# A graph layer in one kernel: the projection groups, the last chunk's scoring and the opening of the kernel are put in another order

## The edit

The second block's rows are loaded ahead of the weights, and its statistics are worked out ahead of the search for first edges; the first hidden product is split around a search step, and the attention weights' product is put later. In the edge stage, four projection groups (`FIRST`) stand ahead of the first chunk's sum, and the other 56 are spread over the other 40 steps. ScalarE evacuates the first two of them ahead of weighing chunk 0. The wide sums stand behind a step's groups, the second of them three steps after the first. Receivers are gathered ahead of a chunk's senders (except in chunk 0), and the last chunk is scored in two halves, each with its own semaphore. A wait of the sync engine for the last chunk's transfers, ahead of reading back the sums, is left out.

```diff
@@ -287,7 +290,10 @@
 
         def mix_groups(u):
 
-            return range(GROUPS * u // MIX_STEPS, GROUPS * (u + 1) // MIX_STEPS) if u < MIX_STEPS else ()
+            if u == 0:
+                return range(0, FIRST)
+            spread = lambda v: FIRST + (GROUPS - FIRST) * v // (MIX_STEPS - 1)
+            return range(spread(u - 1), spread(u)) if u < MIX_STEPS else ()
 
         in_psum = lambda q: PS_FROM <= q < QC - 2
         sum_bank = lambda q: 5 if PS_FROM - 1 <= q < QC - 1 else 5 + q % 2
@@ -338,11 +344,11 @@
                 sp.dma_start(W_BUFS[i], W[r * 128:r * 128 + 128, :]).then_inc(w_ld[i % 4], 16)
 
             load_rows_of_x(0)
+            load_rows_of_x(1)
             sp.dma_start(wd, W_down.rearrange("(k p) h -> p k h", p=128)).then_inc(ld_wd, 16)
             sp.dma_start(wl, Wl.rearrange("(k p) h -> p k h", p=128)).then_inc(ld_wd, 16)
             sp.dma_start(wr, Wr.rearrange("(k p) h -> p k h", p=128)).then_inc(ld_wd, 16)
             sp.dma_start(att8[:, :], att.rearrange("h d -> (h d)").partition_broadcast(128)).then_inc(ld_wd, 16)
-            load_rows_of_x(1)
             load_rows_of_x(2)
             sp.wait_ge(tab_ready, 1)
             sp.dma_start(edge_tab.rearrange("(p b) w -> p b w", p=PR), tab_sb).then_inc(tab_stored, 16)
@@ -495,13 +500,18 @@
                     pool.wait_ge(sums, q - RING + 1)
                 elif q:
                     pool.wait_ge(w_pe, (9, 14, 16)[q - 1])
+                def receivers():
+                    g.indirect_dma_start(XR[:, r, :], None, xr_tab[:, :], bass.IndirectOffsetOnAxis(nidx[:, q:q + 1], 0)).then_inc(
+                        xl_here[r], 16)
+
+                if q:
+                    receivers()
                 for j in range(G):
-                    g.indirect_dma_start(XL[:, r, j, :], None, xl_tab[:, :],
-                                         bass.IndirectOffsetOnAxis(TAB[:, q, j:j + 1], 0)).then_inc(xl_here[r], 16)
+                    g.indirect_dma_start(XL[:, r, j, :], None, xl_tab[:, :], bass.IndirectOffsetOnAxis(TAB[:, q, j:j + 1], 0)).then_inc(
+                        last_here if q == QC - 1 and j >= HALF else xl_here[r], 16)
                 if q == 0:
                     pool.wait_ge(xr_stored, 32 * NB)
-                g.indirect_dma_start(XR[:, r, :], None, xr_tab[:, :],
-                                     bass.IndirectOffsetOnAxis(nidx[:, q:q + 1], 0)).then_inc(xl_here[r], 16)
+                    receivers()
             pool.wait_ge(g_pe, T)
             pool.wait_ge(mix_pe, GROUPS - 2)
             g.memset(blk[0:PR, 0:1000], 0.0).then_inc(acc_zero, 1)
@@ -706,6 +716,8 @@
                     last = a.activation(nk[:, t:t + 1], ssk[:, t, 0:1], ACT.Sqrt, bias=ssk[:, t, 1:2])
                 last.then_inc(nk_act, 1)
 
+            key(0)
+            key(1)
             weigh(0, 0)
             weigh(1, 1)
             for u in range(QC - 2):
@@ -715,7 +727,7 @@
                 for n in mix_groups(u):
                     if n >= 4 * T:
                         query(n)
-                    elif n % 4 < 2:
+                    elif n % 4 < 2 and u:
                         key(n)
                 if u < 2 * KD:
                     r, h = u // 2, u % 2
@@ -920,43 +932,43 @@
             at.add(v.tensor_copy(rmsw[:, :], ps[3][:, 0:KD]))
             row_stats(0)
             row_factors(0)
+            row_stats(1)
             dve.wait_ge(search_pe, 2)
             for i in range(RK):
                 c = slice(512 * i, min(512 * i + 512, N))
                 last = TT(less[:, c], ps[5 + i][0:PR, 0:c.stop - c.start], nrow[0:PR, c], ALU.is_lt)
             last.then_inc(search_dve, 1)
             at.wait()
+            row_factors(1)
             dve.wait_ge(ld_wd, 64)
             for k in range(KD):
                 last = TS(wd[:, k, :], wd[:, k, :], rmsw[:, k:k + 1], None, ALU.mult)
             last.then_inc(wd_ready, 1)
+
+
+            dve.wait_ge(search_pe, 3)
+            v.memset(ix[:, 2, T:], float(E))
+            v.tensor_copy(ix[:, 2, 0:T], ps[3][0:PR, 0:T]).then_inc(search_dve, 1)
+            dve.wait_ge(search_dve, 2)
+            first = ix[:, 2, 0:T]
+
+            def floor_div(to, a, d, margin, w):
+                at.link(TS(ix[:, w, 0:T], a, 1.0 / d, -margin, ALU.mult, ALU.add))
+                at.link(TS(to, ix[:, w, 0:T], RNE, -RNE, ALU.add, ALU.add))
+
+            floor_div(ix[:, 4, 0:T], first, G, 0.45, 3)
+            at.link(STT(ix[:, 5, 0:T], ix[:, 4, 0:T], -float(G), first, ALU.mult, ALU.add))
+            at.link(TS(ix[:, 5, 0:T], ix[:, 5, 0:T], 0.5, None, ALU.is_gt))
+            dve.wait_ge(search_pe, 4)
+            at.link(TT(ix[:, 6, 0:T], ps[3][0:PR, 16:16 + T], first, ALU.is_gt))
+            TT(ix[:, 7, 0:T], ix[:, 5, 0:T], ix[:, 6, 0:T], ALU.mult).then_inc(search_dve, 1)
             TS(att2[:, :], att8[:, :], NEG_SLOPE, None, ALU.mult)
             at.link(TS(att8[:, :], att8[:, :], 1.0 - NEG_SLOPE, None, ALU.mult))
             for i, w in enumerate((wl, wr)):
                 at.link(TT(tmpX, w, att2[:, None, :].to_broadcast([128, 2, HID]), ALU.mult))
                 last = RED(wlin[:, :, H * i:H * i + H], heads_view(tmpX), AXX, ALU.add)
                 at.link(last)
-            dve.sem_inc(wlin_ready)
-
-
-            dve.wait_ge(search_pe, 3)
-            v.memset(ix[:, 2, T:], float(E))
-            v.tensor_copy(ix[:, 2, 0:T], ps[3][0:PR, 0:T]).then_inc(search_dve, 1)
-            dve.wait_ge(search_dve, 2)
-            first = ix[:, 2, 0:T]
-
-            def floor_div(to, a, d, margin, w):
-                at.link(TS(ix[:, w, 0:T], a, 1.0 / d, -margin, ALU.mult, ALU.add))
-                at.link(TS(to, ix[:, w, 0:T], RNE, -RNE, ALU.add, ALU.add))
-
-            floor_div(ix[:, 4, 0:T], first, G, 0.45, 3)
-            at.link(STT(ix[:, 5, 0:T], ix[:, 4, 0:T], -float(G), first, ALU.mult, ALU.add))
-            at.link(TS(ix[:, 5, 0:T], ix[:, 5, 0:T], 0.5, None, ALU.is_gt))
-            dve.wait_ge(search_pe, 4)
-            at.link(TT(ix[:, 6, 0:T], ps[3][0:PR, 16:16 + T], first, ALU.is_gt))
-            TT(ix[:, 7, 0:T], ix[:, 5, 0:T], ix[:, 6, 0:T], ALU.mult).then_inc(search_dve, 1)
-            row_stats(1)
-            row_factors(1)
+            dve.sem_inc(wd_ready)
             at.link(TT(ix[:, 8, 0:T], ix[:, 4, 0:T], ix[:, 5, 0:T], ALU.add))
             dve.wait_ge(search_pe, 5)
             at.add(v.memset(ix[:, 9, 0:T], 0.0))
@@ -1030,12 +1042,19 @@
                 r = (q + 2) % RING
                 s = sc[:, r]
                 dve.wait_ge(tab_here[q // TABS], 16 * min(TABS, QC - q // TABS * TABS))
-                dve.wait_ge(xl_here[r], 16 * (G + 1) * uses)
+                parts = [(0, G, xl_here[r], 16 * (G + 1) * uses)]
+                if q == QC - 1:
+                    parts = [(0, HALF, xl_here[r], 16 * (G + 1) * uses - 16 * (G - HALF)), (HALF, G, last_here, 16 * (G - HALF))]
+                dve.wait_ge(parts[0][2], parts[0][3])
                 at.add(TT(pen[:, r, :], TAB[:, q, G:2 * G], ngf[:, q:q + 1].to_broadcast([128, G]), ALU.not_equal))
                 at.link(v.tensor_copy(xr_ps, XR[:, r, 0:HID]))
-                at.link(TT(msg, XL[:, r, :, 0:HID], xr_ps[:, None, :].to_broadcast([128, G, HID]), ALU.add))
-                at.link(STT(msg, msg, 0.0, att_ps[:, None, :].to_broadcast([128, G, HID]), ALU.max, ALU.mult))
-                at.link(RED(s, msg.rearrange("p j (h d) -> p j h d", h=H), AXX, ALU.add))
+                for i, (a, z, here, count) in enumerate(parts):
+                    if i:
+                        dve.wait_ge(here, count)
+                    m, wide = msg[:, a:z], lambda row: row[:, None, :].to_broadcast([128, z - a, HID])
+                    at.link(TT(m, XL[:, r, a:z, 0:HID], wide(xr_ps), ALU.add))
+                    at.link(STT(m, m, 0.0, wide(att_ps), ALU.max, ALU.mult))
+                    at.link(RED(s[:, a:z], m.rearrange("p j (h d) -> p j h d", h=H), AXX, ALU.add))
                 at.link(TT(s, s, XL[:, r, :, HID:], ALU.add))
                 at.link(TT(s, s, XR[:, r, None, HID:HID + H].to_broadcast([128, G, H]), ALU.add))
                 at.link(STT(s, pen[:, r, :, None].to_broadcast([128, G, H]), -BIG, s, ALU.mult, ALU.add))
@@ -1143,6 +1162,8 @@
             score(0, 0, 1)
             score(1, 1, 1)
             message(0, 0)
+            for n in range(2, FIRST):
+                key_value(n)
             for u in range(QC):
                 if u + 2 < QC:
                     score(u + 2, u + 2, (u + 2) // RING + 1)
@@ -1166,11 +1187,11 @@
                 if u in NORM_STEPS:
                     key_scales(NORM_STEPS.index(u))
                 for h in range(2):
-                    if u == NORM_STEPS[-1] + 7 + 2 * h:
+                    if u == NORM_STEPS[-1] + 7 + 3 * h:
                         dve.wait_ge(g_wide, h + 1)
                         v.tensor_copy(gbc[:, 512 * h:512 * h + 512], ps[3][0:PR, :]).then_inc(g_dve, 1)
                 for n in mix_groups(u):
```

(42 more changed lines are left out.)

## What the kernel has to compute

```python
xn = _layernorm(x)
h  = rms_norm(xn) * rms_w @ W_down                  # 1250 x 256
xl, xr = h @ Wl, h @ Wr                             # four heads of 64
msg = xl[src] + xr[dst]
e = einsum('ehd,hd->eh', where(msg > 0, msg, 0.2 * msg), att)
out = segment_softmax(e, dst) weighted sum of xl[src]   # per receiver
gnn = out @ W_up
Q, K, V = xn @ W_q.T, xn @ W_k.T, xn @ W_v.T        # Q and K scaled to length 1
mix = Q * (sum(K * V) / n)
x = x + gnn + mix
x = x + ffn(_layernorm(x))                          # one shared and two routed experts
```

## Baseline

| what | before |
|---|---|
| time, median of 3 runs | 1185.92 us (1184.58 to 1188.46) |
| the profiled execution's own time, and its span | 1188.29 us, 1186.5 us |
| granted TensorE clock, mean | 0.959 |
| busy: TensorE, VectorE, ScalarE, GpSimd | 1075.7, 744.7, 618.0, 563.0 us |
| mean of one projection matmul (L1487), x960 | 597 ns |
| one pass of a chunk's score (L1036, L1037, L1038), x42 each | 2.82 us |
| mean of one gather of senders (L499), x420 | 0.945 us |

### One profiled run, no edit

How to read it: one execution, slowest core, us unless ns; L and a number is a source line. 1 busy time by engine, 2 the same in 40 slices (tenths; PEclk the granted TensorE clock), 3 DMA queues, 4 the chain that set the end, 5 groups by cost and what they waited for, 6 DMA issues and landing times.

```text
span 1186.5 us, 12944 instructions
## 1 busy us (share of the span) xinstructions
PE 1075.7 (91%) x3580; PEld 620.9 (52%) x3580; DVE 744.7 (63%) x1164; ACT 618.0 (52%) x2204; POOL 563.0 (47%) x587
## 2 busy tenths in 40 slices
PE   6898489999999999998989998969999988999995
PEld 4787245555565565554645454536556645444442
DVE  7642779888988989887877775877535521122211
ACT  2445688897988988787787697233000000111110
POOL 0277777777777777777676640040000041222210
PEclk9899789999989999999799899989999999999998
DMA  9667445545544444447774546733333122322221
GB/s 217 214 221 247 140 133 151 153 133 154 153 134 133 116 135 134 136 134 249 245 249 142 151 121 201 235 126 131 97 116 120 37 70 71 105 84 88 85 82 44
DMA packets 77424, 168.58 MB, mean 142 GB/s; under 512 B 23220, under 2 KB 39804, under 8 KB 77355
## 3 DMA queue, kind: packets, MB, share of 16 engines
q0 software_dynamic: 40448, 87.71, 26.6%
q1 hardware_dynamic: 36349, 79.53, 20.4%
q10 hardware_dynamic: 558, 0.52, 0.1%
HBM read 134.89 MB, written 34.32 MB: 143 GB/s over the span
## 4 chain that ended last, share of the span: by engine, by line
PE 72%; DVE 10%; POOL 6%; issue 4%; ACT 3%; DMA 3%; DVEq 0%; ACTq 0%; SPq 0%; POOLq 0%
PE ps L1373 42%; PE ps L1487 23%; POOL arena L499 6%; PE ps L1589 2%; DMA XR<-xr_tab,nidx 2%; DVE arena L1036 1%; DVE arena L1037 1%; DVE sc L1038 1%; ACT arena L675 1%; PE ps L1621 1%; PE ps L1576 1%; DMA arena<-o_d 1%; PE ps L1393 1%; PE ps L1381 1%; DVE arena L1056 1%
## 5 line engine op out<-in xcount | busy, mean ns | idle before, releaser
L499 POOL DMA_INDIRECT arena<-xl_tab,TAB x420 | 397.1, 945 | 145.8 <-issue 123.1
L1487 PE MATMUL ps<-WT,blk 128*125 128x512 f32 x960 | 424.3, 597 | 1.2 <-ACT WT L599 1.2
L1487 PEld LDWEIGHTS ps<-WT,blk 128*125 128x125 f32 x960 | 180.1, 190 | 211.8 <-issue 208.8
L675 ACT ACTIVATE arena<-arena,sc 128x64 f32<-128x64 f32 x1056 | 256.7, 333 | 1.4
L1373 PE MATMUL ps<-WT,blk 128*125 (+3 forms) x632 | 249.5, 551 | 8.3 <-DVE arena L1271 3.3
L1373 PEld LDWEIGHTS ps<-WT,blk 128*125 128x125 f32 x632 | 115.6, 190 | 129.2 <-issue 121.5
L1373 PE MATMUL ps<-arena,ident 128*128 128x256 f32 x498 | 129.0, 413 | 31.9 <-DVE arena L1059 16.6
L675 ACT ACTIVATE ps<-arena,sc 128x64 f32<-128x64 f32 x624 | 151.2, 297 | 0.0
L1373 PEld LDWEIGHTS ps<-arena,ident 128*128 128x128 f32 x498 | 102.9, 209 | 66.5 <-issue 34.3
L1036 DVE TENSOR_TENSOR arena<-arena,ps 128x2560 f32<-128x2560 f32 x42 | 118.5, 2821 | 1.4
L1037 DVE SCALAR_TENSOR_TENSOR arena<-arena,ps 128x2560 f32<-128x2560 f32 x42 | 118.5, 2820 | 1.4
(11 more groups left out here) (299 smaller groups left out, 1066.7 us busy)
## 6 DMA issues: line engine op xcount, KB each, us to landing
blk<-xnT_d SPq DMA_DIRECT2D x20, 500.0 KB, 6.8
WT<-in_L_ffn_w_dram SPq DMA_DIRECT2D x4, 2048.0 KB, 17.1
arena<-xl_tab,TAB POOLq DMA_INDIRECT x420, 2.8
o_d<-oo SPq DMA_DIRECT2D x40, 128.0 KB, 2.1
xnT_d<-WT SPq DMA_DIRECT2D x5, 1000.0 KB
q_d<-wraw SPq DMA_DIRECT2D x10, 500.0 KB
arena<-q_d SPq DMA_DIRECT2D x10, 500.0 KB
arena<-in_x_dram SPq DMA_DIRECT2D x10, 500.0 KB
```

Of the source, the lines that this page charges most:

```text
L499: g.indirect_dma_start(XL[:, r, j, :], None, xl_tab[:, :], bass.IndirectOffsetOnAxis(TAB[:, q, j:j + 1], 0)).then_inc(xl_here[r], 16)
L675: last = a.mul(to, m, sc[:, r, j, h:h + 1])
L1487: last = mm(ps[n % 3][0:PR, :], XB[i % 2][:, c, :], wt[:, w, c, half], start=c == 0, stop=c == KD - 1)
```

## On the chip

The edit saved 1.5% of the run time.

| what | before | after |
|---|---|---|
| time, median of 4 runs each | 1187.19 us (1184.58 to 1188.96) | 1169.2 us (1165.93 to 1171.45) |
| ratio, 95% interval | | 0.9848 (0.9816 to 0.988) |
| the profiled execution, and its span | 1188.29, 1186.5 us | 1169.01, 1167.1 us |
| granted TensorE clock, mean | 0.959 | 0.968 |
| first and last sender gather start | 105.1, 697.2 us | 98.6, 676.2 us |

The kernel is 18 us faster. The profiled spans differ by 19.4 us, and all of that stands already where the stored sums are read back (715.0 - 694.25 = 20.75 us); what follows is no faster. Of the 20.75 us, 6.5 us stand at the first gather, and about 14 us come between it and the read-back.

The account below looks back on a forecast made before the run. The prediction took GpSimd's indirect transfers to pace the edge stage, with 20.2 us lost waiting for TensorE. It summed 12.5 (that wait) + 2 (halves) + 5 (opening) = 19.5 us off, giving 1166.5 us, range 1156 to 1178.

Parts of the forecast that it names:

- GpSimd paces the edge stage and loses 20.2 us to TensorE: Edge stage: 462 indirect transfers need about 576 us without a stop; of 20.2 us waiting for TensorE, 11 to 14 vanish.
- TensorE fell behind at the start, and the four groups repair it, with the wide sums as a small addition: First chunk: TensorE waited 16.2 us; three groups moved there take 20 us off later steps; wide sums lose most waiting.
- The rest of GpSimd's wait stays, because transfers land late while weights load: Edge stage: what remains of GpSimd's 20.2 us wait stays, as transfers land late while the shared weights load.
- Scoring the last chunk in halves, 2 us: Final score: halves take about 4 us off, but the stored sums' load ends near it, so 2 us counted.
- Gathering the receivers first, nothing: Edge stage gathers: receivers first is worth nothing, because the same eleven transfers must land.
- The opening, 5 us: Before the edges: second block's statistics run earlier, TensorE's 4.88 us wait goes, the index releases GpSimd earlier; 5 us counted.
- The way to a slower kernel, the second block's rows holding up VectorE: Opening: rows loaded first hold VectorE's queue, search and weights come 4 us late, ring waits remain: 1190 us; slower 0.03.

## Afterwards

### Why the prediction was right in sum and wrong in several parts

The forecast was 1166.5 us, and the changed kernel took 1169.2 us against 1187.19 us (ratio 0.9848, 0.9816 to 0.988). The main cause of the 18 us is that GpSimd, which starts the transfers that the edge stage lives on, begins earlier and no longer has to wait for TensorE to free a slot: its first sender gather starts at 98.6 instead of 105.1 us, and its wait for TensorE fell from 20.2 to 1.8 us. The earlier opening is worth about 8 us: with it alone put back the changed kernel took 1177.49 us, and the first gather started at 104.4 us. TensorE's lag is worth at least as much: with a quarter of the projection's matmuls left out of the kernel before, so that TensorE had 77 us less to do, it took 1177.12 us instead of 1185.22 us, 8.1 us less, and two of GpSimd's stops (3.1 and 1.1 us) were still there. The changed kernel gained nothing by the same lightening (1169.32 us). How the 18 us divide between the two is known only to a few us.

- **GpSimd paces the edge stage and loses 20.2 us to TensorE.** The wait and its place (the last chunks) were right, and so was the pace without stops: the changed kernel's sender gathers take 577.6 us from the first start to the last, where 576 us were worked out. That GpSimd set the pace before the change was half of it: in the chain of work that ended last, the projection's matmuls on TensorE stood with 23% of the span and the sender gathers with 6%; now it is 11% and 17%. Of the 20.2 us I expected 11 to 14 us to go, for 12.5 us of time; 18.4 us went. By the medians that was worth some 8 to 10 us; the two profiled runs differ by 14 us between the first gather and the read-back of the stored sums.
- **TensorE fell behind at the start, and the four groups repair it, with the wide sums as a small addition.** This step failed. The four projection groups put ahead of the first chunk's sum were to fill TensorE's early wait of 16.2 us. With them alone put into the kernel before, it took 1183.92 us against 1184.78 us, nothing measurable. With the wide sums (eight short matmuls each, on an input from VectorE) moved alone, again in the kernel before, it took 1177.94 us against 1185.22 us, 7.3 us. The wide sums stood ahead of a step's groups and waited for VectorE 3.79 and 3.51 us, right where the last chunks wait for slots; with the slower matmuls behind those waits they took 12.3 us of TensorE's time, and four stops of GpSimd, 10.3 us, followed them. I had read their price off the wait alone. After the 16.2 us wait GpSimd made no stop longer than 0.3 us for TensorE before 594 us.
- **The four groups count only beside the others.** With one group instead of four in the changed kernel it took 1174.91 us, 5.7 us more. In the profile of the kernel with the four groups alone, GpSimd's stop of 7.15 us near 594 us is down to 1.19 us; moving the wide sums alone left it at 6.93 us. With the groups but not the wide sums' move, TensorE arrived earlier at the first wide sum and waited 6.97 us there instead of 3.79 us.
- **The rest of GpSimd's wait stays, because transfers land late while weights load.** Wrong. Transfers still landed late (the chain of waits of the changed kernel holds one of 6.43 us from 579.57 us and one of 8.75 us from 648.71 us, where the median from issue to landing is 2.8 us), but with TensorE no longer behind, none of it became a wait of GpSimd.
- **Scoring the last chunk in halves, 2 us.** Nothing: with the halves and the receivers' order put back the kernel took 1168.19 us. In the changed kernel VectorE reached the last chunk when all of it had landed. The read-back waits for an earlier chunk's stored sum in any case: before and after, VectorE stands 3 us waiting for the sums after it is done with the last maxima (2.97 and 3.13 us).
- **Gathering the receivers first, nothing.** Borne out with the same run, in which both were undone together.
- **The opening, 5 us.** The mechanism held, the size was off: 6.5 us at the first gather and about 8 us of time. The term counted TensorE's wait of 4.88 us for the second block. The transposes behind that wait, at a granted clock of 0.50, took 3.60 us; without it they take 1.94 us at a clock of 1.00. The head start is kept only where TensorE keeps up: with the four groups and the wide sums both undone the kernel took 1181.91 us against 1184.78 us, and the interval of the ratio (0.995 to 1.0024) holds no change.
- **The way to a slower kernel, the second block's rows holding up VectorE.** It did not come: VectorE waited 0.73 us for these rows.

That the sum came out within 3 us of the measurement is in part luck: an opening put some 3 us too low stood beside halves put 2 us too high and, by the medians, a gain in GpSimd's wait put too high; and most of that gain had been credited to the four groups, which bring none alone.

What stays open: the parts do not add up. The four groups and the opening are each worth nothing measurable without the other parts, and 6 and 8 us in the changed kernel. The waits show part of it (a head start spent at the next wait), in one profiled run of each kernel. The runs of one kernel lie up to 15 us apart, and no run here shows why.

### What to carry to other kernels

When a producer stops for a free buffer, look up what the freeing engine did just ahead of those stops before its longest wait anywhere: here filling a wait of 16.2 us alone gained nothing measurable, and moving two waits of under 4 us, which stood just ahead of the stops, gained 7.3 us. Price a wait in TensorE's queue with the matmuls behind it as well. And before an edit is credited with a gain, run it alone and leave it out alone; for the four groups the two differed by about 5 us (0.9 us alone, 5.7 us left out).

### What the runs showed of the hardware that was not expected

The two short waits of TensorE at the wide sums cost more than their length: 12.3 us for 7.3 us of waiting. The kernel before around its two wide sums, and between them (stretch, length, then busy time and instructions of TensorE, its weight loads, VectorE, ScalarE and GpSimd, then TensorE's granted clock, DMA share, GB/s):

```profile
605.00:619.00 14.00, 14.00 (x40) 7.17 (x38) 7.78 (x7) 10.26 (x41) 10.65 (x12) 1.00 0.78 228
623.00:628.00 5.00, 4.84 (x14) 2.80 (x15) 4.93 (x8) 4.97 (x22) 3.77 (x4) 0.66 0.44 126
628.00:632.00 4.00, 4.00 (x11) 1.83 (x10) 3.97 (x2) 4.00 (x18) 3.01 (x4) 1.00 0.35 100
...
655.00:660.00 5.00, 4.72 (x12) 3.15 (x13) 4.93 (x5) 5.00 (x22) 3.78 (x4) 0.50 0.77 221
```

After a wait of 3.79 us the granted clock was 0.66 of full speed over the next 5 us, and after one of 3.51 us it was 0.50, the lower of the two levels (1.2 instead of 2.4 GHz); with the engine kept busy it was 1.00. In the changed kernel the group behind the first wide sum took 7.03 us instead of 8.44 us. The changed kernel still pays this price elsewhere: behind waits of 2.94 and 3.25 us for VectorE's messages, at 655 and 670 us, its sums took 4.51 and 4.39 us instead of 2.75 us, at a granted clock of 0.63 and 0.62.

The Trainium skill, in "TensorE: Matmul & The Clock Gate", section "HAM oscillation — how this bites in real kernels", describes this for a kernel that waits for DMA between its groups of matmuls: TensorE is throttled again and starts the next group slow. This trace agrees, for waits on VectorE, with the 0.50 behind the second wide sum.
